# Probabilities transposed by a trip through HBM and a block transpose on VectorE, in a fused decoder layer

**Profile.** How to read it: one execution, slowest core, us unless ns; L and a number is a source line. 1 busy time by engine, 2 the same in 40 slices (tenths; PEclk the granted TensorE clock), 3 DMA queues, 4 the chain that set the end, 5 groups by cost and what they waited for, 6 DMA issues and landing times.

```text
span 479.8 us, 11059 instructions
## 1 busy us (share of the span) xinstructions
PE 466.3 (97%) x4276; PEld 388.5 (81%) x4276; DVE 393.6 (82%) x692; ACT 270.4 (56%) x469; POOL 275.4 (57%) x307
## 2 busy tenths in 40 slices
PE   8999999999999999999999999999999999979995
PEld 8878887878888888888888888888888888757774
DVE  2678788888889888988888888898988789777656
ACT  4473647846384638364835483648355736675435
POOL 3386645845395539554945593559356643756504
PEclk9999999999999999999999999999999999999998
DMA  8966200350115011601141026101210000000004
GB/s 283 299 209 122 80 1 1 89 154 1 46 44 153 0 44 44 154 0 44 44 122 43 33 49 148 44 0 44 87 44 0 25 0 3 1 1 2 0 2 175
DMA packets 47653, 31.60 MB, mean 66 GB/s; under 512 B 21385, under 2 KB 40073, under 8 KB 47626
## 3 DMA queue, kind: packets, MB, share of 16 engines
q1 hardware_dynamic: 47626, 31.25, 22.6%
HBM read 29.15 MB, written 2.10 MB: 65 GB/s over the span
## 4 chain that ended last, share of the span: by engine, by line
PE 85%; SPq 4%; DVE 3%; ACT 3%; issue 2%; DMA 1%; POOL 1%; ACTq 0%; POOLq 0%
PE bank L329 26%; PE bank L330 25%; PE bank L331 25%; PE bank L437 7%; SPq L253 2%; PE bank L446 2%; DMA WQr<-in_L_xattn_wq_dram 1%; PE bank L335 1%; ACT VWh L859 1%; DVE BST L1284 1%; ACT WQr L859 0%; SPq L257 0%; DVE XTl L1236 0%; DVE X L1435 0%; PE bank L471 0%
## 5 line engine op out<-in xcount | busy, mean ns | idle before, releaser
L1857 POOL TENSOR_TENSOR QS<-QS,SIN 128x512 f32<-128x512 f32 x64 | 83.0, 1297 | 115.9 <-ACT QS L859 115.4
L329 PE MATMUL bank<-XTh,WQh 128*128 128x512 f32 x256 | 101.0, 395 | 0.0
L330 PE MATMUL bank<-XTl,WQh 128*128 128x512 f32 x256 | 99.8, 390 | 0.0
L331 PE MATMUL bank<-XTh,WQl 128*128 128x512 f32 x256 | 99.8, 390 | 0.0
L1236 DVE TENSOR_TENSOR VWl<-bank,VWh 64x512 fp32r<-64x512 f32 x120 | 82.5, 688 | 14.8 <-ACT VWh L859 13.2
L859 ACT ACTIVATE VWh<-bank 64x512 fp32r<-64x512 f32 x128 | 75.8, 592 | 21.1 <-PE bank L331 18.8
L859 ACT ACTIVATE QS<-bank 128x512 f32<-128x512 f32 x64 | 38.3, 598 | 69.5 <-PE bank L331 69.3
L1368 DVE TENSOR_TENSOR bank<-bank,COS 128x512 f32<-128x512 f32 x64 | 44.6, 697 | 15.0 <-ACT QS L859 14.0
L329 PEld LDWEIGHTS bank<-XTh,WQh 128*128 128x128 f32 x256 | 48.1, 188 | 10.5 <-DVE QR L1380 0.2
L331 PEld LDWEIGHTS bank<-XTh,WQl 128*128 128x128 f32 x256 | 48.0, 188 | 10.2
L330 PEld LDWEIGHTS bank<-XTl,WQh 128*128 128x128 f32 x256 | 48.1, 188 | 9.6
(11 more groups left out here) (171 smaller groups left out, 954.2 us busy)
## 6 DMA issues: line engine op xcount, KB each, us to landing
WQr<-in_L_xattn_wq_dram SPq DMA_DIRECT2D x16, 512.0 KB, 3.7
WOr<-in_L_xattn_wo_dram SPq DMA_DIRECT2D x8, 1024.0 KB, 5.9
KVr<-in_L_xattn_wk_dram SPq DMA_DIRECT2D x8, 256.0 KB, 6.1
KVr<-in_L_xattn_wv_dram SPq DMA_DIRECT2D x8, 256.0 KB, 6.2
out_dram<-X SPq DMA_DIRECT2D x8, 256.0 KB, 2.0
X<-in_x_dram SPq DMA_DIRECT2D x3, 512.0 KB, 10.2
FT<-in_L_attn_w_dram SPq DMA_DIRECT2D x4, 256.0 KB, 4.6
WOr<-in_L_attn_w_dram SPq DMA_DIRECT2D x4, 256.0 KB, 5.6
```

The costliest lines, as they stand in the source:

```text
L329: pe.matmul(o, lh, rh, start=start, stop=False)
L330: pe.matmul(o, lh, rl, start=False, stop=False)
L331: return pe.matmul(o, ll, rh, start=False, stop=stop)
L1857: pool.tensor_tensor(q, q, SIN[:, :].unsqueeze(1).broadcast_to([P, 2, S]), ALU.mult)\
```

**Starting point.**

| what | value |
|---|---|
| median of 3 runs | 480.42 us (480.29 to 480.72) |
| the profiled execution: time, span | 481.57 us, 479.8 us |
| TensorE busy | 466.3 us, 97% of the span |
| VectorE, ScalarE, GpSimd busy | 393.6, 270.4, 275.4 us |
| chain that ended last: TensorE's share | 85% |
| half-size transposes of SM on TensorE | 208, first at 94.3 us, last at 376.7 us |
| full transposes of SM on TensorE | 24, from 390.3 us |
| store of an X tile, 256 KB | 2.0 us from issue to landing |

**Reference program.**

```python
q = (query @ wq).reshape(4, 256, 32, 128).transpose(0, 2, 1, 3)
k = (key @ wk).reshape(4, 64, 8, 128);  v = (value @ wv).reshape(4, 64, 8, 128)
k, v = (jnp.repeat(a, 4, axis=2).transpose(0, 2, 1, 3) for a in (k, v))
q, k = apply_rope(q, pos), apply_rope(k, pos_k)
scores = jnp.einsum('bhqd,bhkd->bhqk', q, k) / scale
attn = jax.nn.softmax(scores + m[:, None, :, :], axis=-1)
out = jnp.einsum('bhqk,bhkd->bhqd', attn, v)
out = out.transpose(0, 2, 1, 3).reshape(4, 256, 4096) @ wo
```

**Patch.** GpSimd's product leaves the probabilities in SM as before. SyncE then saves a unit's 256 KB to HBM and loads them back into a new tile PB in four loads, with its 32 x 32 blocks permuted; VectorE transposes within the blocks, from PB back into SM. ScalarE takes the high part from SM, and the low part moves from VectorE to GpSimd. TensorE no longer transposes in the groups 0 to 6 and for unit 0 of the last group; units 1 to 3 of that group keep the transpose on TensorE. The two banks set free are used by other visits, and the orders of all engines are changed; units 2 and 3 of the last group keep their scores in KVr.

```diff
+        PB = sb("PB", [P, HALF])
+        SAVE = nc.dram_tensor("probs_save", (2, P, HALF), F32, kind="Internal").ap()
...
+        def sm_unit(g, u):
+
+            if isinstance(g, int) and g == LAST and u > 1:
+                return KVr[:, u % 2, :, :].rearrange("p c n -> p (c n)")
+            return SM[:, u % 2, :]
...
+            def spread(g, u):
+
+                n = UNITS * g + u
+                sp.wait_ge(sm["p_done"], n + 1)
+                load(SAVE[u % 2], SM[:, u % 2, :], "p_saved")
+                if n > 0:
+                    sp.wait_ge(sm["pt_turned"], n)
+                sp.wait_ge(sm["p_saved"], 16 * (n + 1))
+                for i in range(4):
+                    src = SAVE[u % 2].rearrange("(j r) (t i s) -> i r t j s", r=32, i=4, s=32)
+                    load(PB[32 * i:32 * i + 32, :].rearrange("r (t j s) -> r t j s", t=4, s=32), src[i], "pt_in")
...
                 load_wq(g + 1, 0)
+                if g > 0:
+                    spread(g - 1, 2)
+                sp.wait_ge(sm["wo_lo"], G * (g + 1))
+                load_wo(g + 1)
+                if g > 0:
+                    spread(g - 1, 3)
+                if g + 2 < HKV:
+                    sp.wait_ge(sm["wkv_lo"], 2 * (g + 2))
+                    load_kv(g + 2)
                 if 0 < g < PIECES:
                     sp.wait_ge(sm["ft_turned"], g)
                     load_piece(g)
-                sp.wait_ge(sm["wo_lo"], G * (g + 1))
-                load_wo(g + 1)
-                if g + 2 < HKV:
-                    sp.wait_ge(sm["wkv_lo"], 2 * (g + 2))
-                    load_kv(g + 2)
+                spread(g, 0)
                 sp.wait_ge(sm["wq_lo"], G * (g + 1) + 2)
                 load_wq(g + 1, 1)
+                spread(g, 1)
+            for u in (2, 3):
+                spread(LAST - 1, u)
+            spread(LAST, 0)
...
-            def pair_transposes():
-
-                for n in range(8):
-                    for a in range(2):
-                        r = slice(64 * a, 64 * a + 64)
-                        m = pe.transpose(t_quads()[:, a, n, :], SM[r, n // 4, n % 4 * P:(n % 4 + 1) * P], ID[r, r])
-                return m
-
             def score_pair(g, u):
 
-                pe.wait_ge(sm["p_done"], UNITS * g + u - 1)
                 pe.wait_ge(sm["q_rot"], 2 * UNITS * g + 2 * u + 2)
                 if u == 1:
                     pe.wait_ge(sm["k_rot"], g + 1)
                 pe.sem_inc(sm["s_begun"], 1)
-                pair_transposes().then_inc(sm["t_mm"], 2)
                 unit_scores(u - 1)
                 unit_scores(u).then_inc(sm["s_mm"], 2)
...
             with pe.Fori(1, LAST) as g:
                 pe.wait_ge(sm["k_cos"], g + 1)
                 query(g, 0, 0)
+                pe.wait_ge(sm["x_added"], n_added(g - 2, 6))
+                value_out(g - 1, 5, 6)
+                pe.wait_ge(sm["s_sub"], n_unit(g - 1, 1))
+                score_pair(g - 1, 3)
                 pe.wait_ge(sm["x_added"], n_added(g - 2, 7))
-                value_out(g - 1, 5, 6)
-                pe.wait_ge(sm["x_added"], n_added(g - 2, 6))
                 value_out(g - 1, 6, 7)
                 pe.wait_ge(sm["q_rot"], n_rot(g - 1, 3, 0))
                 values(g)
...
                 value_out(g - 1, 7, 3)
                 pe.wait_ge(sm["q_rot"], n_rot(g - 1, 3, 1))
                 query(g, 0, 1)
-                pe.wait_ge(sm["s_sub"], n_unit(g - 1, 1))
-                pe.wait_ge(sm["vw_lo"], n_vw(g - 1, 6))
-                score_pair(g - 1, 3)
                 pe.wait_ge(sm["v_lo"], g + 1)
                 query(g, 1, 0)
-                pe.wait_ge(sm["vw_lo"], n_vw(g - 1, 7))
-                value_out(g, 0, 3)
-                pe.wait_ge(sm["pt_lo"], n_unit(g - 1, 1))
+                pe.wait_ge(sm["vw_lo"], n_vw(g - 1, 5))
                 attend(g - 1, 0)
-                pe.wait_ge(sm["pt_lo"], n_unit(g - 1, 1))
+                pe.wait_ge(sm["vw_lo"], n_vw(g - 1, 6))
                 attend(g - 1, 1)
                 pe.wait_ge(sm["q_rot"], n_rot(g, 0, 1))
                 query(g, 1, 1)
                 pe.wait_ge(sm["x_added"], n_added(g - 1, 1))
                 attend(g - 1, 2)
+                pe.wait_ge(sm["vw_lo"], n_vw(g - 1, 7))
+                attend(g - 1, 3)
                 pe.wait_ge(sm["x_added"], n_added(g - 1, 0))
-                attend(g - 1, 3)
+                value_out(g, 0, 6)
                 pe.wait_ge(sm["q_rot"], n_rot(g, 0, 0))
                 query(g, 2, 0)
+                pe.wait_ge(sm["s_sub"], n_unit(g - 1, 3))
+                score_pair(g, 1)
                 pe.wait_ge(sm["x_added"], n_added(g - 1, 2))
-                value_out(g, 1, 6)
-                pe.wait_ge(sm["vw_lo"], n_vw(g, 0))
-                value_out(g, 2, 3)
+                value_out(g, 1, 7)
                 pe.wait_ge(sm["q_rot"], n_rot(g, 1, 1))
                 query(g, 2, 1)
-                pe.wait_ge(sm["s_sub"], n_unit(g - 1, 3))
-                pe.wait_ge(sm["vw_lo"], n_vw(g, 1))
                 pe.wait_ge(sm["x_added"], n_added(g - 1, 3))
-                score_pair(g, 1)
-                pe.wait_ge(sm["vw_lo"], n_vw(g, 2))
-                value_out(g, 3, 3)
+                value_out(g, 2, 3)
                 pe.wait_ge(sm["q_rot"], n_rot(g, 1, 0))
                 query(g, 3, 0)
-                pe.wait_ge(sm["pt_lo"], n_unit(g - 1, 3))
-                attend(g - 1, 4)
+                pe.wait_ge(sm["vw_lo"], n_vw(g, 0))
+                value_out(g, 3, 6)
                 pe.wait_ge(sm["q_rot"], n_rot(g, 2, 0))
                 keys(g + 1)
-                pe.wait_ge(sm["vw_lo"], n_vw(g, 3))
+                pe.wait_ge(sm["vw_lo"], n_vw(g, 1))
+                attend(g - 1, 4)
+                pe.wait_ge(sm["vw_lo"], n_vw(g, 2))
                 attend(g - 1, 5)
-                pe.wait_ge(sm["pt_lo"], n_unit(g - 1, 3))
-                attend(g - 1, 6)
                 pe.wait_ge(sm["q_rot"], n_rot(g, 2, 1))
                 query(g, 3, 1)
+                pe.wait_ge(sm["vw_lo"], n_vw(g, 3))
+                attend(g - 1, 6)
                 pe.wait_ge(sm["x_added"], n_added(g - 1, 4))
                 attend(g - 1, 7)
...
             def pt_hi(g, u):
-                act.wait_ge(sm["t_mm"], UNITS * g + u + 1)
-                if u % 2 == 0 and counted(g):
-                    act.wait_ge(sm["pv_mm"], NT * g - 4 + 2 * u)
-                copy(PTh[:, u // 2, u % 2, :], bank[:, t_bank(g, u), :]).then_inc(sm["pt_hi"], 1)
-
-            def pt_hi_pair(g, u):
-                act.wait_ge(sm["t_mm"], UNITS * g + u + 1)
-                if counted(g):
-                    act.wait_ge(sm["x_added"], n_added(g - 1, 2 * u + 1))
-                copy(pt_quads(PTh, u // 2), t_quads()).then_inc(sm["pt_hi"], 2)
+                act.wait_ge(sm["pt_turned"], UNITS * g + u + 1)
+                copy(PTh[:, u // 2, u % 2, :], SM[:, u % 2, :]).then_inc(sm["pt_hi"], 1)
+
+            def pt_hi_last(u):
+                act.wait_ge(sm["t_mm"], u)
+                if u < 3:
+                    act.wait_ge(sm["pv_mm"], NT * LAST - 4 * (2 - u))
+                copy(PTh[:, u // 2, u % 2, :], bank[:, t_bank(LAST, u), :]).then_inc(sm["pt_hi_last"], 1)
...
+            def pt_turn(g, u):
+
+                dve.wait_ge(sm["pt_in"], 64 * (UNITS * g + u + 1))
+                dve.transpose(SM[:, u % 2, :], PB[:, :]).then_inc(sm["pt_turned"], 1)
+
+            def pt_lo_last(u):
+                dve.wait_ge(sm["pt_hi_last"], u)
                 at = (slice(0, P), u // 2, u % 2)
-                lo_part(PTl[at], bank[:, t_bank(g, u), :], PTh[at]).then_inc(sm["pt_lo"], 1)
-
-            def pt_lo_pair(g, u):
-                dve.wait_ge(sm["pt_hi"], UNITS * g + u + 1)
-                lo_part(pt_quads(PTl, u // 2), t_quads(), pt_quads(PTh, u // 2)).then_inc(sm["pt_lo"], 2)
...
             for g in range(1, LAST):
+                pt_turn(g - 1, 0)
                 q_cos(g, 0, 0)
                 vw_lo(g - 1, 5, 6)
-                row_inverse(g - 1, 1)
+                mask_scores(g - 1, 2)
+                row_max(g - 1, 2)
                 vw_lo(g - 1, 6, 7)
                 v_lo(g)
+                pt_turn(g - 1, 1)
+                shift(g - 1, 2)
+                mask_scores(g - 1, 3)
                 vw_lo(g - 1, 7, 3)
                 q_cos(g, 0, 1)
-                ft_turn(g - 1)
-                mask_scores(g - 1, 2)
-                row_max(g - 1, 2)
-                pt_lo_pair(g - 1, 1)
+                row_max(g - 1, 3)
                 q_rot(g, 0, 0)
+                q_rot(g, 0, 1)
+                shift(g - 1, 3)
+                accumulate(g - 1, 0)
+                row_sum(g - 1, 2)
+                accumulate(g - 1, 1)
+                row_inverse(g - 1, 2)
                 q_cos(g, 1, 0)
-                q_rot(g, 0, 1)
-                accumulate(g - 1, 0)
-                mask_scores(g - 1, 3)
-                accumulate(g - 1, 1)
-                shift(g - 1, 2)
```

(277 more changed lines are left out.)

105 lines of the change are left out of this document (39 added, 66 removed).

**Effect.** Slower: a run takes 7.0% more time than it did.

| | before | after |
|---|---|---|
| median | 480.57 us (480.29 to 480.79) | 514.17 us (512.89 to 514.78) |
| span of the profiled execution | 479.8 us | 512.7 us |
| six groups of the loop, from the start of one score pair to that of the same pair six groups on | 281.95 us | 313.33 us |
| everything else in the span | 197.85 us | 199.37 us |
| 128 x 512 block transposes of probabilities on VectorE | none | 29 |

The kernel became slower: ratio 1.0696, interval 1.0674 to 1.0718, or 33.6 us. The two profiled executions differ by 32.9 us, and all but 1.5 us of that lies in the loop, where a group went from 46.8 us to 52 us (the mean of the last five of the six). (The pair is that of units 2 and 3; it starts at 94.95 and 376.90 us before, at 88.44 and 401.77 us after.)

What follows compares the result with a forecast made beforehand. TensorE was taken to set the time where the change acts. From 480.4 us, 9.5 us of transposes (8.5 plus about 1.0) were taken off and 1.5 us of waits added: 472.4 us, range 468.5 to 479.0.

Steps and rivals of the forecast that it cites:

- What bounds the kernel: Loop over the KV groups: TensorE, busy throughout at clock 1.00, sets the time, so work taken from it shortens the kernel.
- What the transposes give back: TensorE, ahead of score pairs: 16 small transposes cost 0.65 us a pair, so 13 pairs give 8.5 us.
- the 1.0 us that was added for 12 larger transposes near the end: TensorE, last groups: 12 of 24 full transposes go, at twice 0.65/16 each, giving about 1.0 us, an estimate.
- 6 to 7 us a unit: Trip through HBM: one save of some 2.0 us, four load issues of about 0.49, last landing about 2.3 after issue.
- 8 to 15 us for that chain, so most of it should be hidden: Trip through HBM: the new visits leave about 8 to 15 us for it, so most of its time is hidden.
- The strongest way to the other side: VectorE's block transposes wait for loads behind weights: some 2 us lost per group, seven groups, near 485 us; slower 0.12.
- 1.5 us for all waits in the new orders: Loop and newly ordered last group: 1.5 us taken off the gain for waits.

**Why the prediction was wrong.**

**The main cause.** The kernel went from 480.6 to 514.2 us because in every iteration of the loop the store of the last unit's probabilities to HBM is issued behind a 1 MB load of weights and lands 5.8 to 6.7 us after its issue instead of 2.0. VectorE reaches that unit's block transpose and stands there for up to 3.9 us, in its fixed order, with the rotation of the next queries behind it. TensorE waits for those, 2.4 to 4.0 us in each of six groups and 20.2 us in all. At each of these stops the granted clock falls to 0.5, and TensorE's 22.0 us of work in those stretches cost about 11 us more than at full clock, an estimate. With the store alone issued ahead of the weight load the kernel took 490.2 us; with the order as it is and the load cut to 256 KB it took 490.2 us too. So 24.0 of the 33.6 us are this one collision. (The stops and the slow clock are 31 us; less comes back because TensorE makes more short stops once the long one is gone: 2.66 us in a group where there were about 1.6.)

**What bounds the kernel: right before, wrong after.** The prediction took TensorE as the only bound, with nothing but waits to be kept small. That held before, where it was busy for 229.9 of 230 us. After the change it was busy for 213.3 of the same 230 us, at a mean granted clock of 0.96.

**What the transposes give back: right in the timeline, small in the sum.** The prediction read 0.65 us for a set of 16 from the distance of two starts, not from the sum of their durations (0.229 us each, 3.7 us a set), and got 8.5 us for 13 sets. With 14 of the 16 left out of the kernel before, a pair gave back 0.43 us in the timeline, as the two that stayed still hold 0.21, and the group fell from 46.79 to 45.95 us; the whole kernel gained 4.5 us. With all 16 gone a group would have taken about 45.5 us, an estimate, which gives 7.7 us for the six of the loop. Of the 1.0 us that was added for 12 larger transposes near the end nothing could be seen: outside the loop the changed kernel took 1.5 us more.

**The step that failed: "6 to 7 us a unit", with "8 to 15 us for that chain, so most of it should be hidden".** This was the price of one trip of a unit's probabilities through HBM and the room that the new order leaves for it. It took the landings of a quiet queue, 2.0 us for a store and 2.3 us for a small load, and left out that the queue brings other things at that moment, although it said that the same queue brings the weights. For the last unit of one of the loop's groups the way from the product to the turned tile took 15 us: 3.2 until SyncE came to it behind the four loads of the unit before and the weights, 6.4 to land, 2.0 until the last of the four loads was issued (0.64 us each, not 0.49), 3.3 for its landing. The room was judged rightly: VectorE came to that transpose 11 us after the product was ready and stood there for the other 3.7. Allowed for all waits together were 1.5 us; the collision alone took 24.0.

**The strongest way to the other side was the right mechanism at the wrong size.** The prediction's own rival named VectorE waiting in its order for loads that stand behind the weights, and gave it 2 us lost in each of seven groups and 485 us in all. TensorE's stops were 3.3 us on average in six groups, and the rival did not name what comes with a long stop: about 11 us at half the clock, in one group 2.5 us on top of the 4 us of the stop. With a chance of 0.12 for a slower kernel it was held for unlikely, though both of its parts, the fixed order and the large load ahead, could be read off the change.

**The second miss: 1.5 us for all waits in the new orders.** With the whole trip left out, the turned tile fed from a constant, the kernel still took 488.7 us, 8.3 us above the one before and about 16 us above the predicted time, though the trip was gone. TensorE makes several short stops in each group there, 2.65 us together, where the order before had 0.40; the difference is more than the 1.3 us a group which the transposes gave back, and together they give 47.7 us for a group, where 47.9 were measured. Two guesses at a single cause failed: the longest stop (0.93 us a group, at the bank that the values and the next query share) was removed and gave 2.2 of 6.5 us, and it came back at the next visit; with GpSimd's new subtractions cut to a fifth of their duration on top of that the time was the same within its interval, 487.4 against 488.0 us. What sets the pace of a group in that order stays open. With the trip left out the chain passes through VectorE, ScalarE and GpSimd in turn (TensorE has 41% of it, against 85% before), so a cycle through several engines is likely, but that is an argument and no run shows it. That the old order had been fitted to TensorE more closely than the new one is not shown either: the trip was not put into the old order.

**What to carry to other kernels.**

A trip through HBM inside a loop has the latency of the queue at that moment, not that of an empty one: look at what is issued just ahead of it, and put small, awaited transfers ahead of large ones whose data is needed later. On an engine with a fixed order, a wait for a late transfer holds everything behind it, so price it by what stands behind the wait, and add the slow clock after a long stop of TensorE. When work is taken from an engine that is busy without a gap and its order is rewritten too, count the short stops of the new order before counting the gain: the kernel keeps only the difference.

**What had not been expected.**

- In the loop a store of 256 KB landed 2.0 us after its issue with no large load just ahead of it, 3.0 to 3.5 us behind a 256 KB load, 4.6 to 4.7 us behind a 512 KB load (unit 1's save behind the query weights) and 5.8 to 6.7 us behind a 1 MB load.
- The slow clock came with each of the six long stops, the shortest 2.4 us, and cost about half as much as the stops themselves: about 11 us beside 20.
- 16 half-size transposes hold TensorE for 0.65 us, and two hold it for 0.21: the first two carry a third of the price, so leaving out 14 of the 16 gives 0.43 us and not seven eighths of 0.65.
- Each short stop of TensorE costs about 0.1 us more than the wait itself: the second start after a stop comes 0.33 to 0.34 us after it, against 0.23 in a steady run.
- The order of the queue was worth 24.0 us in a kernel where all transfers of probabilities together, once put in the better order, cost 1.5 us (490.2 us with them, 488.7 without).
